# Fewer output tiles normalised and turned beside attention, and the behind-attention order rearranged

### Which function is being tuned?

```python
xg = _gn(x)                                  # 32 groups of channels
xn = _layernorm(xg over channels, gamma1, beta1)
q, k, v = split(xn @ w_qkv + b_qkv)          # 8 heads of 64
o = softmax(q @ k.T * 64 ** -0.5) @ v        # per head
o = _layernorm(o over channels, gamma2, beta2)
out = x + (o @ w_out + b_out + xn)
```

### Which lines change?

Only tile 0 goes through normalising and turning beside the last units, with its four turns at units 24, 25, 27 and 28; the statistics of tile 1 are put at units 23 and 24. Tiles 1 to 3 are normalised and turned behind the last unit, each turn of tile t + 1 ahead of the projection of tile t. Loads of the next x wait for the last scores where they waited for the last product with V. VectorE's order behind attention is a new one, in which the first statistics of x come ahead of the first residual.

```diff
--- before.py
+++ after.py
@@ -62,11 +62,11 @@
 
 
 LOAD_OB, LOAD_Z = 5, 14
-OUT_EARLY = 2
-OUT_STATS = {20: (0, (0, 1)), 21: (1, (0, 1)), 28: (2, (0,)), 29: (2, (1,))}
+OUT_EARLY = 1
+OUT_STATS = {20: (0, (0, 1)), 23: (1, (0,)), 24: (1, (1,)), 28: (2, (0,)), 29: (2, (1,))}
 OUT_STD = 22
-OUT_NORM = {22: (0, 0, 4), 24: (1, 0, 2), 25: (1, 2, 4)}
-OUT_TURN = {24 + n: divmod(n, NK) for n in range(OUT_EARLY * NK)}
+OUT_NORM = {22: 0}
+OUT_TURN = {24: (0, 0), 25: (0, 1), 27: (0, 2), 28: (0, 3)}
 BANK_TURN = BANK_PROJ
 BANK_OUT = BANK_MX
 BANK_VAR = [6, 7]
@@ -392,7 +392,7 @@
                     beside(b, HEADS // 2 - 1, slot, u)
 
                 if not final:
-                    sp.wait_ge(pv_done, b * (HEADS * UNITS) + HEADS * UNITS)
+                    sp.wait_ge(s_ready, b * (2 * HEADS * UNITS) + 2 * HEADS * UNITS)
                     load_x(b, 1)
 
                 def store_y(t, c):
@@ -638,13 +638,14 @@
                     if not slot.has_next:
                         beside_last(b, u)
 
-                output_hi(b, *OUT_TURN[UNITS - 1])
+                output_std(b, 1)
+                output_std(b, 2)
                 take_output(Slot(b + 1, 0, 0), -1)
-                output_std(b, 2)
-                for n in range(2 * NK, NT * NK):
-                    if n == 2 * NK + 2:
+                for t in range(1, NT):
+                    if t == 2:
                         output_std(b, 3)
-                    output_hi(b, *divmod(n, NK))
+                    for k in range(NK):
+                        output_hi(b, t, k)
                 if not final:
                     norm_first(b, 1)
 
@@ -741,17 +742,15 @@
                 nc.vector.tensor_scalar(rs2[:, 4 * t:4 * t + 4], mv2[:, 4 * t:4 * t + 4, 1], EPS, None,
                                         ALU.add).then_inc(ve2_ready, 1)
 
-            def output_norm(b, t, first=0, end=4):
+            def output_norm(b, t):
                 r = rs2[:, 4 * t:4 * t + 4]
-                if first == 0:
-                    dve.wait_ge(std2_ready, b * NT + t + 1)
-                    nc.vector.reciprocal(r, r).then_inc(inv2_ready, 1)
-                    dve.wait_ge(inv2_ready, b * NT + t + 1)
-                for i in range(4 * t + first, 4 * t + end):
+                dve.wait_ge(std2_ready, b * NT + t + 1)
+                nc.vector.reciprocal(r, r).then_inc(inv2_ready, 1)
+                dve.wait_ge(inv2_ready, b * NT + t + 1)
+                for i in range(4 * t, 4 * t + 4):
                     on = nc.vector.tensor_scalar(ob[:, i, :], ob[:, i, :], mv2[:, i, 0:1], rs2[:, i:i + 1],
                                                  ALU.subtract, ALU.mult)
-                if end == 4:
-                    on.then_inc(on_ready, 1)
+                on.then_inc(on_ready, 1)
 
             def output_lo(b, t, k):
                 n = t * NK + k
@@ -772,7 +771,7 @@
                     for half in halves:
                         output_stats(b, t, half)
                 if u in OUT_NORM:
-                    output_norm(b, *OUT_NORM[u])
+                    output_norm(b, OUT_NORM[u])
                 if u - 1 in OUT_TURN:
                     output_lo(b, *OUT_TURN[u - 1])
 
@@ -922,36 +921,55 @@
                     if not slot.has_next:
                         beside_last(b, u)
 
-                output_lo(b, *OUT_TURN[UNITS - 1])
+                output_norm(b, 1)
                 output_norm(b, 2)
+                output_lo(b, 1, 0)
+                if not final:
+                    channel_stats(b, 1, 0)
                 take_fold(b * HEADS + (HEADS - 1), NT - 1, 0, direct=True, bank=BANK_ACC)
-                for half in range(2):
-                    output_stats(b, 3, half)
-                for c in range(NK):
-                    output_lo(b, 2, c)
-                    if c == 1:
-                        output_norm(b, 3)
-                    residual(b, 0, c)
-                    if not final and c > 1:
-                        channel_stats(b, 1, c - 2)
-                for c in range(NK):
-                    output_lo(b, 3, c)
-                    if not final and c == 2:
-                        channel_moments(b, 1)
-                    residual(b, 1, c)
-                    if not final and c < 2:
-                        channel_stats(b, 1, c + 2)
-                if final:
-                    for t in (2, 3):
-                        for c in range(NK):
-                            residual(b, t, c)
-                else:
+                output_lo(b, 1, 1)
+                residual(b, 0, 0)
+                output_lo(b, 1, 2)
+                output_stats(b, 3, 0)
+                residual(b, 0, 1)
+                output_lo(b, 1, 3)
+                output_stats(b, 3, 1)
+                residual(b, 0, 2)
+                if not final:
+                    channel_stats(b, 1, 1)
+                output_norm(b, 3)
+                output_lo(b, 2, 0)
+                residual(b, 0, 3)
+                output_lo(b, 2, 1)
+                if not final:
+                    channel_stats(b, 1, 2)
+                residual(b, 1, 0)
+                output_lo(b, 2, 2)
+                residual(b, 1, 1)
+                if not final:
+                    channel_stats(b, 1, 3)
+                output_lo(b, 2, 3)
+                residual(b, 1, 2)
+                if not final:
+                    channel_moments(b, 1)
+                output_lo(b, 3, 0)
+                residual(b, 1, 3)
+                if not final:
                     group_moments(b, 1)
-                    residual(b, 2, 0)
+                output_lo(b, 3, 1)
+                residual(b, 2, 0)
+                if not final:
                     group_variance(b, 1)
                     group_scale(b, 1)
+                output_lo(b, 3, 2)
+                if not final:
                     group_norm(b, 1, 0)
-                    residual(b, 2, 1)
+                residual(b, 2, 1)
+                output_lo(b, 3, 3)
+                if final:
+                    for t, c in ((2, 2), (2, 3), (3, 0), (3, 1), (3, 2), (3, 3)):
+                        residual(b, t, c)
+                else:
                     group_norm(b, 1, 1)
                     group_norm(b, 1, 2)
                     residual(b, 2, 2)
@@ -1223,13 +1241,11 @@
                 for u in range(-LAG, 0):
                     probs_times_v(after, u)
 
-                beside_out = {divmod(1 + n, NK): divmod(OUT_EARLY * NK + n, NK) for n in range((NT - OUT_EARLY) * NK)}
                 for t in range(NT - 1):
                     for c in range(NK):
-                        if (t, c) in beside_out:
-                            turn_outputs(b, *beside_out[t, c])
-                        if not final and t == 2 and c < 2:
-                            group_sums(b, 1, c)
+                        turn_outputs(b, t + 1, c)
+                        if not final and t == 2 and c in (1, 2):
+                            group_sums(b, 1, c - 1)
                         project_out(b, t, c)
                         if (t, c) == (0, 0):
                             fold_output(after, -1, bank=BANK_ACC)
```

### Where does the old version spend its time?

How to read it: one execution, slowest core, us unless ns; L and a number is a source line. 1 busy time by engine, 2 the same in 40 slices (tenths; PEclk the granted TensorE clock), 3 DMA queues, 4 the chain that set the end, 5 groups by cost and what they waited for, 6 DMA issues and landing times. The chain is left out here.

```text
span 3843.3 us, 62339 instructions
## 1 busy us (share of the span) xinstructions
PE 3613.7 (94%) x16432; PEld 2862.2 (74%) x16432; DVE 3241.8 (84%) x5438; ACT 2595.0 (68%) x3802; POOL 2663.9 (69%) x1104
## 2 busy tenths in 40 slices
PE   3999999998899999999889999999988999999988
PEld 1788888876578888887657888787765888888866
DVE  6888888888888888888978888888887888888885
ACT  2577777777367777777636777777753777777774
POOL 5577777776367777777556777777835777777772
PEclk8999999999899999999989999999998999999999
DMA  5222212212422221222242222221223222222122
GB/s 217 61 45 45 47 39 50 42 43 100 134 61 45 48 42 37 48 45 74 79 126 48 45 50 45 50 44 40 76 89 103 49 45 50 45 49 45 39 75 77
DMA packets 326332, 239.48 MB, mean 62 GB/s; under 512 B 225616, under 2 KB 250192, under 8 KB 322896
## 3 DMA queue, kind: packets, MB, share of 16 engines
q1 hardware_dynamic: 325968, 235.29, 24.0%
HBM read 86.02 MB, written 56.62 MB: 37 GB/s over the span
## 5 line engine op out<-in xcount | busy, mean ns | idle before, releaser
L437 POOL TENSOR_TENSOR pl<-probs,ph 128x1024 fp32r<-128x1024 f32 x1024 | 2448.2, 2402 | 837.7 <-ACT ph L550 829.5
L687 DVE TENSOR_REDUCE nm<-ps 128x1 f32<-128x512 f32 x2048 | 1386.5, 683 | 330.4 <-PE ps L1003 326.5
L546 ACT ACTIVATE probs<-ps 128x512 f32<-128x512 f32 x2048 | 1110.3, 594 | 399.3 <-PE ps L1052 375.7
L550 ACT ACTIVATE ph<-probs 128x1024 fp32r<-128x1024 f32 x1024 | 1086.0, 1061 | 298.5 <-PE ps L1033 290.5
L1032 PE MATMUL ps<-ph,v_hl 128*128 128x512 f32 x2048 | 821.7, 401 | 32.6 <-POOL pl L437 17.2
L1051 PE MATMUL ps<-q_hh,k_hl 128*128 128x512 f32 x2048 | 814.8, 398 | 19.7 <-ACT probs L546 19.4
L1052 PE MATMUL ps<-q_lm,k_h 128*128 128x512 f32 x2048 | 810.2, 396 | 0.0
L1033 PE MATMUL ps<-pl,v_hl 128*128 128x512 f32 x2048 | 805.9, 394 | 0.0
L1003 PE MATMUL ps<-k_hl,q_hh 128*128 128x512 f32 x2048 | 697.8, 415 | 39.4 <-DVE nm L687 14.9
L709 DVE TENSOR_TENSOR ps<-ps,probs 128x512 f32<-128x512 f32 x896 | 619.2, 691 | 8.3
L705 DVE TENSOR_TENSOR ps<-ps,probs 128x512 f32<-128x512 f32 x896 | 619.4, 691 | 7.3 <-ACT probs L546 5.1
(11 more groups left out here) (102 smaller groups left out, 2736.4 us busy)
## 6 DMA issues: line engine op xcount, KB each, us to landing
q_hh<-rs SPq DMA_DIRECT2D x224, 128.0 KB, 2.3
k_hl<-rs SPq DMA_DIRECT2D x224, 128.0 KB, 2.4
xb<-in_x_dram SPq DMA_DIRECT2D x16, 1024.0 KB, 8.0
w_halves<-w_scratch SPq DMA_DIRECT2D x128, 128.0 KB, 2.7
z_scratch<-xb SPq DMA_DIRECT2D x16, 1024.0 KB, 4.5
vt<-z_scratch SPq DMA_DIRECT2D x64, 256.0 KB, 3.0
out_dram<-vt SPq DMA_DIRECT2D x64, 256.0 KB, 3.2
k_h<-rs SPq DMA_DIRECT2D x112, 128.0 KB, 2.4
```

The source lines that it names most:

```text
L437: nc.gpsimd.tensor_tensor(pl[:, u % 2, :], probs[:, u % 2, :], ph[:, u % 2, :], ALU.subtract).then_inc(pl_ready, 1)
L546: e = nc.scalar.activation(probs[:, u % 2, i * W:(i + 1) * W], ps[:, BANK_S[(2 * u + i + 64 * s) % 3], :], ACT.Exp, scale=SCALE).then_inc( ...
L550: nc.scalar.activation(ph[:, u % 2, :], probs[:, u % 2, :], ACT.Copy).then_inc(ph_ready, 1)
L687: nc.vector.tensor_reduce(nm4[:, q % 2, i, kc:kc + 1], ps[:, BANK_MX[n % 2], :], op=ALU.max, axis=AX.X, negate=True).then_inc(mx_free[n % ...
```

### How long did it take before?

| | |
|---|---|
| median time of three runs | 3842.64 us |
| the profiled execution: its own time / its span | 3845.16 us / 3843.3 us |
| granted TensorE clock, mean | 0.973 |
| TensorE busy | 3613.7 us (94%) |
| VectorE busy | 3241.8 us (84%) |
| ScalarE busy | 2595.0 us (68%) |
| GpSimd busy | 2663.9 us (69%) |

### What did the forecast say?

The stage beside the last units was taken as not bound by TensorE, the output projection as bound by it. 5 us saved, about 3 given back, some 2.2 a batch, times four about 9: 3834 us, range 3815 to 3850.

### Did it help?

Run time stayed within half a per cent, up by 0.46%.

| | before | changed |
|---|---|---|
| median of six runs | 3842.99 us | 3861.02 us (3858.34 to 3864.46) |
| ratio to before, 95% interval | | 1.0046 [1.0033, 1.0059] |
| profiled execution: own time / span | 3845.16 / 3843.3 us | 3862.27 / 3859.8 us |
| granted TensorE clock, mean | 0.973 | 0.968 |
| TensorE / VectorE busy | 3613.7 / 3241.8 us | 3623.4 / 3228.3 us |

The account below looks back on a forecast made before the run.

Parts of the forecast that it names:

- Beside attention, 5 us a batch won: Last eight score units, not bound by TensorE: four units shorter by about 1 us, and with one normalisation gone 5 us.
- Behind attention, about 3 us a batch given back: Output projection stage, bound by TensorE: moved turns, first turn's wait and new VectorE waits cost about 3 us a batch.
- The terms of the forecast (1.6, 0.5 and 1 to 1.5 us): Output projection stage: four turns on TensorE 1.6 us, the first turn's wait 0.5, new waits in the middle 1 to 1.5.
- The start, 0.5 us: First turn behind attention waits for table load, square root and normalisation, mostly beside the last two units: 0.5 us.
- New waits in the middle, 1 to 1.5 us: Output projection: VectorE's added normalising, four remainders and first statistics of x delay residuals, so projections wait 1 to 1.5 us.
- The way to the other side: VectorE's new order holds residuals back at every second projection, 7 us a batch, not 3: 3851 us; slower had 0.19.
- That the waits for reloaded z only shrink: Behind the projection stage: waits for reloaded z, 2.94 us the longest, shrink only as far as the residuals spread.

### Why was the prediction wrong?

The forecast was 3834 us, some 2.2 us a batch won; measured were 3861 us. Behind attention the change lost 14.3 us a batch where about 3 were forecast; the main cause is a square root on ScalarE that the new order left behind later work, in a stretch where 7.6 of the 14.3 us are lost. With it moved ahead, 4.2 of these 7.6 us and, in all, 11 of the 18 us came back. Projection n below is the n-th of the 16 groups of matmuls of a batch's output projection, from 0; a turn is the transpose of one channel tile on TensorE, and output_hi the scaling and rounding of a turned tile on ScalarE.

- **Beside attention, 5 us a batch won: right, if a little low.** It rested on ScalarE's two passes of 1.34 us for a turn in a unit of 3.58 us, and on 2.5 us for a unit without one. Measured: the first batch's attention ended 6.4 us earlier (942.2 for 948.6), and the last three units took 2.5 us each, GpSimd's pace. From the start of a batch's layer-norm means to its last product with V, the other three batches won 7.7, 7.5 and 5.2 us.
- **Behind attention, about 3 us a batch given back: wrong, and this is the step that failed.** The stage was taken to be bound by TensorE, with room on the other engines. Measured: the next batch's means began 59.6 us behind the last product with V, where it was 45.3, so 14.3 us later, in each of the three batches that prepare a next one; the last batch lost 0.5 us up to its last projection's end. That makes some 43 us lost and 27 won, 17 in all, for 16.5 us between the two profiled spans. The terms of the forecast (1.6, 0.5 and 1 to 1.5 us) also add up to 3.1 to 3.6 and so left 1.4 to 1.9 us a batch and not 2.2; that is small beside the miss.
- **Not in the sum at all: the square root for the next group normalisation.** This is the main cause. ScalarE's program has it behind the last output_hi; with a tile more to turn, the last turn comes three projections later, and VectorE waits 4.73 us for the root, TensorE 4.37 us for the residual behind it, and then runs at a clock of 0.72 and 0.60 in the next two stretches of 5 us. Projections 10 to 12 took 13.1 us in place of 5.5. With the root moved ahead of the last output_hi alone, they took 8.9 us and the kernel 3850.0 us, 11 of the 18 us less (ratio 1.0017 for 1.0046). The prediction read VectorE's new order but not ScalarE's old one, in which the same call now stood behind later work. As single edits the two costs below weigh about as much, some 10 us each on top of this one.
- **The start, 0.5 us: mis-sized, 3.4 us at projection 1.** VectorE comes to the normalising of tile 1 only when it has done its part of the last units, so this doesn't hide behind them: the first projection started 1.5 us behind the last product with V in place of 0.2 ahead of it, and ran at half clock for most of its length. The projection doesn't need the turn ahead of it; with it put first as well, the kernel took 3841.5 us beside 3846.3 for the kernel before in the same runs (ratio 0.9988 for 1.0017, some 11 us). Part of that is clock: in three of the four batches the clock then stayed at 1.00, where with the turn first TensorE paused and the clock was down to between 0.51 and 0.56 in the 5 us behind the last product with V. Having fewer turns beside the last units is not enough by itself to bring the clock down, as these batches have as few; what else decides it there stays open. The early load of x, the other thing new in that stretch, is ruled out: in the kernel before it changed nothing (3843.3 us), and in the last batch, which loads no x, the clock fell to 0.50 all the same.
- **New waits in the middle, 1 to 1.5 us: too small, 3.7 us.** One normalisation and two groups of statistics of x at 2.46 us fall between residuals there, and VectorE runs full. With three quarters of each group of statistics left out and the square root moved, the kernel took 10 us less than with the root alone (ratio 0.9991 for 1.0017), though this leaves out work that the kernel before has too, spread thinner. Putting one residual ahead of that normalisation instead gained nothing (3861.0 us): the wait went from projection 5 to 6.
- **The way to the other side** was VectorE's queue at every second projection, 7 us a batch and 3851 us. The side was right; the large waits were at two places, not at every second projection, and the larger one was ScalarE's order seen through VectorE.
- **That the waits for reloaded z only shrink: near enough.** The 2.94 us of before are gone; with everything later it was worth nothing.

The moved turns themselves don't lose: in the last batch they cost 0.5 us behind attention, and with two queue positions mended (the square root's and the first turn's) the changed kernel ends below the kernel before, by 0.12% with an interval of [0.9978, 0.9997] for the ratio. What stays open is how the remaining 3.4 us between projections 10 and 12, with the root moved, divide between the later last turn and VectorE's order around group normalisation; no run separates these.

### What carries over to other kernels?

When work moves to later, go through the queue of every engine that takes part, not only the one that was reordered, and ask of each small operation that starts the next stage what now stands ahead of it: a square root of 0.19 us behind a late activation cost over 4 us a batch. A stage's spare time is to be counted where the work lands: VectorE was busy for 37.3 of 47.6 us behind attention, yet full for over 12 us on end where the moved work was put. There the one exchange of order that was tried gained nothing, and less load gained 10 us.

### What was not expected of the hardware?

The granted clock fell to 0.50 beside the last units with no idle stretch of TensorE over 1.25 us, at a busy share of 2.89 and 2.94 in two stretches of 5 us; in the kernel before it stayed at 1.00 with 3.46 and 2.62 and an idle stretch of 2.38 us. It also isn't the same from batch to batch of one kernel: with the square root alone moved, it held at 1.00 up to the last product with V in three batches and fell ahead of it in the third. The idle time before each product with V in the changed kernel:

```profile
934.91 0.50 PE L1050 MATMUL ps<-ph,v_hl 128*128 128x512 f32 x1 [1.25 <-POOL pl L437]
...
937.24 0.55 PE L1050 MATMUL ps<-ph,v_hl 128*128 128x512 f32 x1 [1.14 <-POOL pl L437]
937.59 0.63 PE L1051 MATMUL ps<-pl,v_hl 128*128 128x512 f32 x1
```

From 937.59 us on a matmul takes 0.63 us where it took 0.39.
